# Loading the tiles and a float32 input weight over one hardware queue, and converting the weight on two engines

**Profile.** How to read it: one execution, slowest core, us unless ns; L and a number is a source line. 1 busy time by engine, 2 the same in 40 slices (tenths; PEclk the granted TensorE clock), 3 DMA queues, 4 the chain that set the end, 5 groups by cost and what they waited for, 6 DMA issues and landing times.

```text
span 593.2 us, 7817 instructions; the slowest of 8 cores (592.5 to 593.2 us)
## 1 busy us (share of the span) xinstructions
PE 583.0 (98%) x3012; PEld 283.2 (48%) x3012; DVE 163.3 (28%) x272; ACT 138.7 (23%) x239; POOL 70.3 (12%) x111
## 2 busy tenths in 40 slices
PE   6899999999999999999999999999999999999998
PEld 5754474544444444444444444444444444444444
DVE  5678044443003021211212030303121221203033
ACT  2565550100330302122120303030212112130300
POOL 8034000796200000000000000000000000000000
PEclk9999999999999999999999999999999999999999
DMA  8995768740592002804500072090000000212034
GB/s 174 253 319 108 93 122 101 117 69 0 73 174 38 0 2 27 101 15 53 90 1 0 1 97 46 2 141 1 2 0 1 0 1 1 90 54 106 36 124 161
DMA packets 26420, 41.42 MB, mean 70 GB/s; under 512 B 9616, under 2 KB 9872, under 8 KB 26384
## 3 DMA queue, kind: packets, MB, share of 16 engines
q0 software_dynamic: 12752, 29.36, 29.1%
q1 hardware_dynamic: 13632, 11.56, 6.6%
HBM read 51.40 MB, written 8.39 MB: 101 GB/s over the span
## 4 chain that ended last, share of the span: by engine, by line
PE 96%; DMA 3%; POOL 1%; issue 0%; DVE 0%; DVEq 0%; POOLq 0%
PE pb L350 37%; PE pb L331 37%; PE pb L312 9%; PE pb L274 9%; DMA win_sb<-wint 3%; PE pb L294 2%; PE pb L258 0%; POOL acc L174 0%; POOL win_sb L177 0%; DVE acc L476 0%; POOL i L183 0%; DVEq L475 0%; POOLq L77 0%
## 5 line engine op out<-in xcount | busy, mean ns | idle before, releaser
L350 PE MATMUL pb<-w2p,hid 128*128 128x512 bf16 (+1 forms) x1032 | 223.5, 377 | 0.0
L331 PE MATMUL pb<-xn,w1p 128*128 128x512 bf16 x1024 | 223.5, 379 | 0.0
L476 DVE TENSOR_TENSOR acc<-pb,acc 128x512 f32<-128x512 f32 x129 | 88.6, 687 | 353.1 <-PE pb L350 353.1
L564 ACT ACTIVATE hid<-pb,small_sb 128x512 bf16<-128x512 f32 x128 | 88.0, 687 | 368.6 <-PE pb L331 368.6
L350 PEld LDWEIGHTS pb<-w2p,hid 128*128 128x128 bf16 x1032 | 101.1, 98 | 120.1
L331 PEld LDWEIGHTS pb<-xn,w1p 128*128 128x128 bf16 x1024 | 100.0, 98 | 121.0
L274 PE MATMUL pb<-win_sb,xn 128*128 128x512 bf16 (+1 forms) x336 | 60.8, 338 | 1.9 <-ACT xn L492 0.9
L312 PE MATMUL pb<-wout_sb,att 128*128 128x512 bf16 x256 | 55.6, 379 | 0.0
L274 PEld LDWEIGHTS pb<-win_sb,xn 128*128 128x128 bf16 x336 | 32.2, 98 | 27.4 <-issue 2.7
L312 PEld LDWEIGHTS pb<-wout_sb,att 128*128 128x128 bf16 x256 | 25.0, 98 | 29.8
L241 POOL TENSOR_TENSOR acc<-acc,b_sb 128x1024 f32<-128x1024 f32 x16 | 37.2, 2348 | 6.1 <-DVE acc L445 6.1
(11 more groups left out here) (40 smaller groups left out, 88.7 us busy)
## 6 DMA issues: line engine op xcount, KB each, us to landing
w1p<-w POOLq DMA_DIRECT2D x4, 2048.0 KB, 25.7
w2p<-w POOLq DMA_DIRECT2D x4, 2048.0 KB, 19.5
out<-acc SPq DMA_DIRECT2D x31, 256.0 KB, 2.0
acc<-xp POOLq DMA_DIRECT2D x15, 512.0 KB, 24.4
win_sb<-wint POOLq DMA_DIRECT2D x4, 512.0 KB, 15.4
wout_sb<-woutt POOLq DMA_DIRECT2D x1, 2048.0 KB, 17.2
acc<-xp SPq DMA_DIRECT2D x1, 512.0 KB, 4.1
xh<-xp POOLq DMA_DIRECT2D x1, 512.0 KB, 31.9
```

The lines of the kernel that those rows point to most:

```text
L331: mm = pe.matmul(pb[4 + g1 % 4][:, :], w1p[p % 2][:, col:col + 128], xn[:, dc * TOK + c * 512:dc * TOK + (c + 1) * 512], start=(dc == 0), ...
L350: mm = pe.matmul(pb[g2 % 4][:, 0:n], hid[i % 2][:, b * 512 + tt * 128:b * 512 + (tt + 1) * 128], w2p[p % 2][:, b * 1024 + col:b * 1024 + c ...
L476: v.tensor_tensor(dst, pb[g2 % 4][:, 0:n], dst, op=ALU.add).then_inc(s_fin, 1)
L564: sc.activation(hid[i % 2][:, b * 512:(b + 1) * 512], pb[4 + g1 % 4][:, :], AF.Relu, bias=small_sb[:, blk:blk + 1]).then_inc(s_relu, 1)
```

**Timings so far.**

| | before |
|---|---|
| median of 3 runs | 595.29 us |
| the profiled execution's own time | 594.79 us |
| its span, slowest core | 593.2 us |
| spans of the 8 cores | 592.5 to 593.2 us |
| granted TensorE clock, every core | 1.00 |
| TensorE busy | 583.0 us, 98% |
| VectorE, ScalarE, GpSimd busy | 163.3, 138.7, 70.3 us |
| GpSimd's DMA queue | 29.36 MB, 29.1% |
| SyncE's DMA queue | 11.56 MB, 6.6% |
| chain that ended last | TensorE 96%, DMA 3%, GpSimd 1% |

**Computes.**

```python
xn = _layernorm(x)                               # (x - mean) / sqrt(var + 1e-5), over 1024
v = xn @ input_weights.T                         # 1024 x 1024, then split in 8 heads of 128
attended = einsum('hqk,bhkd->bhqd', gaussian_probs, v)
y = attended @ output_weight.T
h = relu(xn @ w1 + b1)                           # 1024 -> 4096
x = x + y + h @ w2 + b2
```

**Patch.** All tiles and the weight are issued by SyncE on its own queue, in the same order as before. The weight stays float32 in the transfer, lands in staging buffers (in places that later hold the output weight and the last tiles' values), and each quarter is converted to bf16 in two halves, one by ScalarE and one by VectorE; TensorE waits for both. VORDER joins three pairs of 256-column groups to 512, tile 1's statistics come ahead of tile 0's normalise, tile 1's transposes ahead of the first group of values, there are fewer warming matmuls (88 for 108), and the refining step has three operations for four or five. The diff, cut to its core:

```diff
-VORDER = [(0, 0, 256), (1, 0, 256), (0, 256, 256), (1, 256, 256), (2, 0, 256), (2, 256, 256),
-          (0, 512, 256), (1, 512, 256), (2, 512, 256), (3, 0, 256), (3, 256, 256), (3, 512, 256),
-          (0, 768, 256), (1, 768, 256), (2, 768, 256), (3, 768, 256)]
+VORDER = [(0, 0, 256), (1, 0, 256), (0, 256, 256), (1, 256, 256), (2, 0, 512),
+          (0, 512, 256), (1, 512, 256), (2, 512, 256), (3, 0, 512),
+          (0, 768, 256), (1, 768, 256), (2, 768, 256), (3, 512, 512)]
...
+    wst = [at(f"wst{q}", 2048, F32, (WOUT_AT, WOUT_AT + 8192, V_AT + 18432, V_AT + 26624)[q]) for q in range(4)]
...  sync
-            sync.dma_start(xin(0)[:, :], xp[0:128, :]).then_inc(s_x[0], 16)
-            sync.wait_ge(s_x[6], 16)
+            def load_x(t):
+                sync.dma_start(xin(t)[:, :], xp[t * 128:(t + 1) * 128, :]).then_inc(s_x[t], 16)
+            def load_win(q):
+                sync.dma_start(wst[q].rearrange("p (h n) -> p h n", h=2),
+                               wint[q].rearrange("h p n -> p h n")).then_inc(s_win[q], 16)
+            load_x(0)
+            load_x(1)
+            load_win(0)
+            load_x(2)
+            load_win(1)
+            load_x(3)
+            load_win(2)
+            load_x(4)
+            load_win(3)
+            for t in range(5, NT):
+                load_x(t)
...  gpsimd: its load_x and load_win (the weight into win_sb) are gone; in root
-                g.tensor_scalar(ve1, mv[:, 2 * t + 1:2 * t + 2], float(np.float32(EPS)), None,
-                                op0=ALU.add).then_inc(s_step, 1)
-                g.tensor_tensor(q, r, r, op=ALU.mult).then_inc(s_step, 1)
-                g.wait_ge(s_step, done + 2)
-                g.tensor_tensor(q, q, ve1, op=ALU.mult).then_inc(s_step, 1)
-                g.wait_ge(s_step, done + 3)
-                g.tensor_scalar(q, q, -0.5, 1.5, op0=ALU.mult, op1=ALU.add).then_inc(s_step, 1)
-                g.wait_ge(s_step, done + 4)
-                g.tensor_tensor(r, r, q, op=ALU.mult).then_inc(s_root, 1)
+                g.tensor_scalar(ve1, mv[:, 2 * t + 1:2 * t + 2], float(np.float32(EPS)), -0.5,
+                                op0=ALU.add, op1=ALU.mult).then_inc(s_step, 1)
+                g.wait_ge(s_step, done + 1)
+                g.tensor_scalar(q, ve1, r, r, op0=ALU.mult, op1=ALU.mult).then_inc(s_step, 1)
+                g.wait_ge(s_step, done + 2)
+                g.tensor_scalar(r, q, 1.5, r, op0=ALU.add, op1=ALU.mult).then_inc(s_root, 1)
...  tensor
-                    pe.wait_ge(s_win[q], 16)
+                    pe.wait_ge(s_wa, q + 1)
+                    pe.wait_ge(s_wd, q + 1)
...
-            warm(44)
+            warm(56)
             transposes(0)
-            warm(36)
+            warm(24)
+            transposes(1)
             values(0)
-            transposes(1)
-            warm(14)
+            warm(8)
             values(1)
-            warm(14)
-            values(2)
             transposes(2)
-            for i in range(3, 7):
+            for i in range(2, 5):
                 values(i)
             transposes(3)
-            for i in range(7, 12):
+            for i in range(5, 9):
                 values(i)
             transposes(4)
...  vector (its refining step is shortened in the same way)
+            def cast_win(q):
+                v.wait_ge(s_win[q], 16)
+                v.tensor_copy(win_sb.rearrange("p (q h n) -> p q h n", q=4, h=2)[:, q, 1, :],
+                              wst[q][:, 1024:2048]).then_inc(s_wd, 1)
...
-            for t in range(5):
+            stats(0)
+            stats(1)
+            normalise(0)
+            cast_win(0)
+            normalise(1)
+            for t in range(2, 5):
                 stats(t)
                 normalise(t)
+                cast_win(t - 1)
...  scalar
+            def cast_win(q):
+                sc.wait_ge(s_win[q], 16)
+                sc.copy(win_sb.rearrange("p (q h n) -> p q h n", q=4, h=2)[:, q, 0, :],
+                        wst[q][:, 0:1024]).then_inc(s_wa, 1)
...
             rstd(0)
+            rstd(1)
+            cast_win(0)
             xn_out(0)
-            rstd(1)
-            value_out(0)
             xn_out(1)
             rstd(2)
+            value_out(0)
             value_out(1)
+            cast_win(1)
+            xn_out(2)
             value_out(2)
-            xn_out(2)
+            rstd(3)
             value_out(3)
-            rstd(3)
-            for i in range(4, 7):
-                value_out(i)
+            cast_win(2)
+            value_out(4)
             xn_out(3)
+            value_out(5)
+            rstd(4)
+            value_out(6)
+            cast_win(3)
             value_out(7)
...
```

More of the change, by code:

```diff
@@ L42 @@
 PB = PW // 128
-VORDER = [(0, 0, 256), (1, 0, 256), (0, 256, 256), (1, 256, 256), (2, 0, 256), (2, 256, 256),
-          (0, 512, 256), (1, 512, 256), (2, 512, 256), (3, 0, 256), (3, 256, 256), (3, 512, 256),
-          (0, 768, 256), (1, 768, 256), (2, 768, 256), (3, 768, 256)]
+VORDER = [(0, 0, 256), (1, 0, 256), (0, 256, 256), (1, 256, 256), (2, 0, 512),
+          (0, 512, 256), (1, 512, 256), (2, 512, 256), (3, 0, 512),
+          (0, 768, 256), (1, 768, 256), (2, 768, 256), (3, 512, 512)]
+NV4 = len(VORDER)
 XT = 9
@@ L64, in out_group @@
     return o, gq * 512, 512
-ROOT_BEHIND = {16: 7, 17: 8, 19: 9, 20: 10, 21: 11, 22: 12, 23: 13, 25: 14, 26: 15, 27: 16}
+ROOT_BEHIND = {13: 7, 14: 8, 16: 9, 17: 10, 18: 11, 19: 12, 20: 13, 22: 14, 23: 15, 24: 16}
 def groups_of(t):
@@ L133, in build_nc @@
     s_win = [sem(f"s_win{i}") for i in range(4)]
+    s_wa, s_wd = sem("s_wa"), sem("s_wd")
     s_wout = sem("s_wout")
@@ L172, in _ @@
         def _(g):
[L173 to L182, removed]
             g.iota(i0[:, :], pattern=[[-1, 128]], base=0, channel_multiplier=1,
                    allow_small_or_imprecise_dtypes=True).then_inc(s_i0, 1)
[L185 to L192, removed]
             g.iota(g0[:, :], pattern=[[-1, GW]], base=REACH[3], channel_multiplier=1,
@@ L199, in root @@
                 r, q, ve1 = rs[:, t:t + 1], nw[:, t:t + 1], ve[:, t:t + 1]
+                done = 2 * (t - NP)
                 g.wait_ge(s_r0, t + 1)
-                done = 4 * (t - NP)
-                g.tensor_scalar(ve1, mv[:, 2 * t + 1:2 * t + 2], float(np.float32(EPS)), None,
-                                op0=ALU.add).then_inc(s_step, 1)
-                g.tensor_tensor(q, r, r, op=ALU.mult).then_inc(s_step, 1)
+                g.tensor_scalar(ve1, mv[:, 2 * t + 1:2 * t + 2], float(np.float32(EPS)), -0.5,
+                                op0=ALU.add, op1=ALU.mult).then_inc(s_step, 1)
+                g.wait_ge(s_step, done + 1)
+                g.tensor_scalar(q, ve1, r, r, op0=ALU.mult, op1=ALU.mult).then_inc(s_step, 1)
                 g.wait_ge(s_step, done + 2)
-                g.tensor_tensor(q, q, ve1, op=ALU.mult).then_inc(s_step, 1)
-                g.wait_ge(s_step, done + 3)
-                g.tensor_scalar(q, q, -0.5, 1.5, op0=ALU.mult, op1=ALU.add).then_inc(s_step, 1)
-                g.wait_ge(s_step, done + 4)
-                g.tensor_tensor(r, r, q, op=ALU.mult).then_inc(s_root, 1)
+                g.tensor_scalar(r, q, 1.5, r, op0=ALU.add, op1=ALU.mult).then_inc(s_root, 1)
             for t in range(NP, NT):
@@ L362, in _ @@
             pe.wait_ge(s_id, 1)
-            warm(44)
+            warm(56)
             transposes(0)
-            warm(36)
+            warm(24)
+            transposes(1)
             values(0)
-            transposes(1)
-            warm(14)
+            warm(8)
             values(1)
-            warm(14)
-            values(2)
             transposes(2)
-            for i in range(3, 7):
+            for i in range(2, 5):
                 values(i)
             transposes(3)
-            for i in range(7, 12):
+            for i in range(5, 9):
                 values(i)
             transposes(4)
-            for i in range(12, 16):
+            for i in range(9, NV4):
                 values(i)
             for t in range(4, NT):
-                values(2 * t + 8)
+                values(NV4 + 2 * (t - 4))
                 if t + 1 < XT:
                     transposes(t + 1)
-                values(2 * t + 9)
+                values(NV4 + 2 * (t - 4) + 1)
             attend(0)
@@ L406, in stats @@
                 v.drain()
[L407 to L413, removed]
+                v.bn_aggr(mv[:, 2 * t:2 * t + 2], st6[t % 2][:, :]).then_inc(s_var, 1)
             def normalise(t):
@@ L419, in normalise @@
                 else:
+                    v.drain()
+                    v.tensor_scalar(ve[:, t:t + 1], mv[:, 2 * t + 1:2 * t + 2], float(np.float32(EPS)), -0.5,
+                                    op0=ALU.add, op1=ALU.mult)
+                    v.drain()
                     v.wait_ge(s_r0, t + 1)
-                    v.scalar_tensor_tensor(q, r, ve[:, t:t + 1], r, op0=ALU.mult, op1=ALU.mult)
```

(40 more changed lines are left out.)

**Outcome.** New time over old: 1.0023, so close to no change.

| | before | after |
|---|---|---|
| median | 595.35 us | 596.57 us (10 runs, 596.29 to 597.23) |
| ratio to before, 95% interval | | 1.0023 (1.0013 to 1.0033) |
| the profiled execution's own time | 594.79 us | 596.58 us |
| spans of the 8 cores | 592.5 to 593.2 us | 592.8 to 594.9 us |
| mean granted clock of the cores | 1.00 | 0.993 to 0.997, one core 1.000 |

The kernel became slower by 0.23%. The medians in this document are over all executions of a kernel, of which a few ran in a slower state of the chip (640 us and more); the ratios leave those out.

What follows compares the result with a forecast made beforehand. TensorE was taken as the bound, idle only early: the third quarter usable 1.6 us earlier, 0.6 us of transposes fitted in and 0.2 us from merged pairs made 2.4 us, so 593.0 us, between 591.2 and 595.6.

Steps and rivals of the forecast that it cites:

- What bounds: Whole kernel: TensorE, 98% of the span, sets the end and is short of useful work only in the first 23 us.
- Transfers without conversion run at 319 GB/s instead of 205 to 210, so the third quarter lands at 20.0 us, 2.5 us earlier: Start, SyncE's queue: first tile at 5.2 us, then 4.7 MB at 319 GB/s in 14.8 us, so landing at 20.0.
- The conversion ends about 1 us behind the landing, and then TensorE goes on: Third weight quarter: halves converted on two engines at once; TensorE goes on at about 21.2 us, 1.6 us earlier.
- Tile 1's statistics ahead of tile 0's normalise cost nothing, since the weights come later: VectorE's start: this order and the shorter refining step about cancel, before the weights arrive; no change in time.
- Tile 3's transposes fit into the wait, and merged groups save 0.2 us: TensorE's start: the fourth tile's transposes, 0.6 us, fit ahead of the third quarter's use; three merged pairs save some 0.2 us.
- a queue at 250 GB/s: Slower case, mixed queue at only 250 GB/s: third quarter converted at about 25.1 us, about 597 us; slower overall had 0.12.

**Why the prediction was wrong.**

The forecast was 593.0 us, 2.4 us faster; the kernel took 596.57, 1.2 us slower (ratio 1.0023, interval 1.0013 to 1.0033).

The main cause that the gain failed to come: nothing that the first stage waits for came earlier. The third quarter of the weight landed at 21.9 us, where it had landed at 22.5 and 20.0 was forecast. On no core did TensorE wait for it then: it still had groups of the first two quarters, and after them tile 3's transposes, which the new order puts first and which began on all eight cores 0.25 to 0.35 us behind the end of tile 3's normalise on VectorE, at 22.0 to 24.5 us. The one core that kept its clock spanned 592.8 us, as in the kernel before (592.5 to 593.2).

The loss came on top, at the start. On the slowest core tile 0's transposes began 2.2 us later (11.66 us for 9.46), behind an idle gap of TensorE that also cost its clock on seven of eight cores. With the gap filled by warming matmuls the ratio was 1.0013 (1.0004 to 1.0022), so that the clock makes about 0.10% of the 0.23%, by ratios whose intervals overlap. What the rest is made of is not settled. With the transfers and the conversion alone, in the order of before, the kernel took 599.61 us, ratio 1.0076 (1.0063 to 1.0090); with the new order alone, on the transfers of before, 596.43 us, ratio 1.0018 (1.0009 to 1.0028). Each part is slower by itself, and together, with the gap filled, they are no worse than the new order alone.

- **What bounds (right).** TensorE sets the end and is short of work only at the start. In both kernels 559.0 us pass from tile 5's transposes to the end; they start 1.75 us later after the change on the slowest core (34.17 and 35.92 us), and that is the loss of its span.
- **Transfers without conversion run at 319 GB/s instead of 205 to 210, so the third quarter lands at 20.0 us, 2.5 us earlier (the step that failed).** The rate did rise, to 317 GB/s, but the landing stayed: 21.9 us for 22.5, and for the fourth quarter 26.9 for 26.7. The profile's GB/s counts what is written. A tile with its quarter was 1.05 MB written but 1.57 MB read in the kernel before, so that 205 to 210 GB/s written are some 310 GB/s read (an estimate from the two sizes), the rate of after: the low rate of the early windows was half-sized writes, not a slow queue. The sum itself was short as well: for the kernel before it gives 5.2 us and 3.15 MB at 207 GB/s, 20.4 us, where the trace has 22.5. It takes the full rate from 5.2 us on, where 234 GB/s were moved from 4 to 8 us after the change, and it leaves out that later transfers share the engines: by 22 us 5.8 MB were written, and the sum counts 5.2. Most of the forecast gain, 2.1 of 2.5 us, was this error. The Trainium skill, "DMA: Bandwidth & Descriptors", section "Issuing engine by pattern", calls transfers issued from the sync or scalar side generally faster than GpSimd's. The trace does not show it here: as means of the cores the four quarters landed 0.1 to 0.7 us earlier.
- **The conversion ends about 1 us behind the landing, and then TensorE goes on (failed).** I took the length of the operation for the delay, and the weight for what TensorE waits for. VectorE's half of the third quarter ended at 24.80 us on the slowest core, 2.9 us behind the landing, because tile 3's normalise stood in front of it. TensorE was not held up by that: it had groups of the first two quarters until 24.30 us, and then tile 3's transposes. The second quarter's conversion did hold it up, by 0.60 us. In the order of before it was held up: with the transfers and the conversion alone the quarter was used 5.8 us behind its landing, and TensorE waited 4.4 to 5.0 us for conversions. Where only half the weight's bytes were loaded, with the gap filled, the kernel just equalled the one before (ratio 1.0000, 0.9990 to 1.0009), because VectorE then needs 4.4 us for each tile without waiting for any transfer, and tile 0 still started 1.9 us late.
- **Tile 1's statistics ahead of tile 0's normalise cost nothing, since the weights come later (failed).** The warming matmuls start earlier, at 1.94 us for 3.75, and end by 6.5 to 7.8 us, while tile 0 is ready only at 10.6 to 11.7: TensorE stands idle for 3.4 to 5.3 us. Part of the delay is tile 0's landing, taken as 5.2 us and measured at 6.5 on the slowest core; with its normalise put first again, and more warming, its transposes came 1.6 us earlier than with the gap filled alone, though tile 1's did not, and the time was no better (596.49 us, with the clock lost on four cores). On seven of eight cores the granted clock was 0.50 behind the gap, the 1.2 GHz level, until 14.8 to 17.5 us; two cores of one execution that started alike, one at 0.50 and one at 1.00, ended 1.1 us apart. The Trainium skill, "TensorE: Matmul & The Clock Gate", section "What's actually happening", has throttled as the default state, which activity releases; the trace agrees, with 0.50 behind the gap and 0.999 to 1.000 as the mean of every core once 60 more warming matmuls fill it.
- **Tile 3's transposes fit into the wait, and merged groups save 0.2 us (the first failed).** The transposes started at 24.54 us on the slowest core, where 21.2 was forecast for the third quarter's groups behind them: tile 3's normalise ended only at 24.20 (22.44 in the kernel before). From them to tile 5's TensorE needs 11.31 to 11.47 us where it does not wait; the old order would need 11.51 for the same groups (10.48 and one group of 1.03, an estimate), so the merged groups gave at most the 0.2 us.

The strongest way to a slower end that I named, a queue at 250 GB/s, had about the right time (597 us) by luck: the rate was high, and the loss came from elsewhere.

Open: with the transfers of before and the rest of the change kept, the gap filled, the kernel was still 0.18% slower. Two of eight cores lost the clock there, and an attention stage that nothing in it touches was 0.4 us longer; why, the trace does not say. The same stage was as much longer in the run without the late conversions (ratio 1.0010, 1.0001 to 1.0019). So how the last 0.1% divides between waits for conversions and the new order is not settled.

**What to carry to other kernels.**

A rate of a converting transfer that is counted in written bytes must be set against the bytes it reads before a faster queue is promised: here the time of landing, not GB/s, was the thing to compare. A sum for a landing should first be made for the kernel before; where it misses the trace there, the miss will look like a gain. Once the order is changed, ask for each wait what ends it now: with the gap filled, TensorE's waits were for tiles normalised on VectorE (2.5 to 4.0 us a core) and hardly for the weight. Work moved from a transfer to an engine costs its place in that engine's queue, not only its length; look up what stands in front of it, and what that waits for. Where a start is bound by arrivals, every reordering of warming work should be checked for an idle stretch of TensorE on each core, since the slowest core sets the time.

**What the runs showed of the hardware that was not expected.**

A float32 weight of 1 MB a quarter, converted in the transfer by GpSimd's queue or carried unconverted by SyncE's, landed within 0.7 us of the same time behind the same neighbours (11.6, 17.1, 22.0 and 26.8 us before, 11.5, 16.3, 21.7 and 26.3 after, means of the eight cores), at 205 to 210 GB/s written from 8 to 24 us in the one case and 317 to 318 in the other.

The record of the granted clock reads 1.00 at the start, while the matmuls tell otherwise: on a core recorded at 1.000 throughout, the first 40 warming matmuls took 4.43 us, 111 ns each, and 36 later ones behind an idle stretch 3.82 us, 106 ns each, where 36 of them take 2.17 us, 60 ns each, at full speed. The length of a known matmul is the safer reading in the first microseconds.
